# Row writes of the router in two pairs, two batches late, and the FFN weight copies behind the first scores

### What does this kernel compute?

```python
# x: 16 batches of 256 tokens of 256 numbers; context: 16 x 77 tokens of 192
xn = layernorm(x)
q = xn @ Wq + lora(xn)                 # 16 heads of 64
k, v = projections of the first 73 context tokens (with lora), 4 more through Wk_ipa, Wv_ipa
out = softmax(q k' / 8) v + softmax(q k_ipa' / 8) v_ipa
x = x + out @ Wo + bo + lora(out)
x2 = layernorm(x)
top_w, top_idx = top 2 of 8 experts by x2 @ gate_w, weights by softmax
x = x + sum over the 2 experts of top_w * (silu(x2 @ w1[e]) @ w2[e])
```

### What was edited?

The row buffer's source `x2n` gets a buffer of its own instead of sharing `xn`, so that ScalarE's `normalise_x(b+2)` need not wait for `row_low` and moves from between the last `ot` evictions to behind the first `exp`. GpSimd writes the rows of batch b-2 in body b: one pair of transfers between the two shifts, the other pair behind the first `normalise`; `row_low` and `weigh_picks` change their place, and the weight subtraction moves up to right behind the second `normalise`. ScalarE's two weight copies move from before `ot(b, 0)` to behind the first copy of scores; SyncE loads the weights of body b+1 as soon as those of b are split. VectorE does `place_rows` behind one `ot` eviction instead of two, and `q(b+1, 1)` ahead of the residual; `slot_i` is written only once the rows that used it before have been written.

```diff
-        x2n = xn
+        x2n = sb("x2n", [P, TPB, DM], F32)
# SyncE
-                    sp.wait_ge(fw_split, b)
...
                 if not last:
+                    sp.wait_ge(fw_split, b + 1)
+                    sp.dma_start(wstage[:], ffn_w[bass.ds(b + 1, 1)].rearrange("a p n -> (a p) n")).then_inc(fw_in, 16)
# GpSimd
                 shift(b, 0)
+                if settled:
+                    scatter(b - 2)
                 shift(b, 1)
                 normalise(b, 0)
+                if settled:
+                    scatter_pick(1)
                 if not first:
                     rstd_2(b - 1)
                 normalise(b, 1)
-                if not first:
-                    row_low(b - 1)
+                pool.wait_ge(fw_hi, b + 1)
+                fw = ...
+                pool.tensor_tensor(fw[1], wstage[:], fw[0], ALU.subtract).then_inc(fw_split, 1)
                 pool.wait_ge(xn_done, b + 1)
...
                 if not first:
                     router_gap(b - 1)
-                pool.wait_ge(fw_hi, b + 1)
-                fw = ...
-                pool.tensor_tensor(fw[1], wstage[:], fw[0], ALU.subtract).then_inc(fw_split, 1)
-                if not first:
+                    row_low(b - 1)
                     weigh_picks(b - 1)
-                    scatter(b - 1)
-                    scatter_pick(1)
# ScalarE
                 copy_scores(b, 0)
                 if not last:
                     xt(b + 1)
+                (the two weight copies)
                 copy_scores(b, 1)
                 exp(b, 0)
+                if x_left:
+                    normalise_x(b + 2)
...
                     row_high(b - 1)
-                (the two weight copies)
                 ot(b, 0)
-                ot(b, 1)
                 if not first:
                     gap_e(b - 1)
-                if x_left:
-                    act.wait_ge(row_lo, b + 1)
-                    normalise_x(b + 2)
-                ot(b, 2)
-                ot(b, 3)
+                for k in range(1, 4):
+                    ot(b, k)
# VectorE
+                dve.wait_ge(scattered, 64 * b + 16)
                 (slot_i)
...
                     q(b + 1, 0)
+                    q(b + 1, 1)
                 if not first:
                     residual(b - 1)
-                if not last:
-                    q(b + 1, 1)
                 sums(b, 1)
...
                 ot(b, 0)
-                ot(b, 1)
                 if not first:
                     place_rows(b - 1, chain)
-                ot(b, 2)
-                ot(b, 3)
+                for k in range(1, 4):
+                    ot(b, k)
```

More of the change, by code:

```diff
@@ L653, in body @@
                 if not first:
-                    sp.wait_ge(fw_split, b)
-                else:
-                    sp.wait_ge(ipa_split, 4)
-                sp.dma_start(wstage[:], ffn_w[b]).then_inc(fw_in, 16)
-                if not first:
                     store_x1(b - 1)
                 if not last:
+                    sp.wait_ge(fw_split, b + 1)
+                    sp.dma_start(wstage[:], ffn_w[bass.ds(b + 1, 1)].rearrange("a p n -> (a p) n")).then_inc(fw_in, 16)
                     sp.wait_ge(pv_mm, 4 * b + 4)
@@ L663, in body @@
                                  ).then_inc(vipa_in, 16)
+            sp.dma_start(wstage[:], ffn_w[0]).then_inc(fw_in, 16)
             body(0, True, False)
@@ L789, in scatter_pick, with body @@
                         row_words[:, t, :], None).then_inc(scattered, 16)
-            def body(b, first, last):
+            def body(b):
+                first, settled = isinstance(b, int) and b == 0, not (isinstance(b, int) and b < 2)
                 shift(b, 0)
+                if settled:
+                    scatter(b - 2)
                 shift(b, 1)
                 normalise(b, 0)
+                if settled:
+                    scatter_pick(1)
                 if not first:
@@ L797, in body @@
                 normalise(b, 1)
-                if not first:
-                    row_low(b - 1)
+                pool.wait_ge(fw_hi, b + 1)
+                fw = [ffnw[:, part, bass.ds(b, 1), :].rearrange("p e n -> p (e n)") for part in (0, 1)]
+                pool.tensor_tensor(fw[1], wstage[:], fw[0], ALU.subtract).then_inc(fw_split, 1)
                 pool.wait_ge(xn_done, b + 1)
@@ L805, in body @@
                     router_gap(b - 1)
-                pool.wait_ge(fw_hi, b + 1)
-                fw = [ffnw[:, part, bass.ds(b, 1), :].rearrange("p e n -> p (e n)") for part in (0, 1)]
-                pool.tensor_tensor(fw[1], wstage[:], fw[0], ALU.subtract).then_inc(fw_split, 1)
-                if not first:
+                    row_low(b - 1)
                     weigh_picks(b - 1)
-                    scatter(b - 1)
-                    scatter_pick(1)
             pool.wait_ge(misc_in, 32)
[L815 to L818, removed]
+            body(0)
+            body(1)
+            with pool.Fori(2, BATCH) as b:
+                body(b)
+            scatter(BATCH - 2)
+            scatter_pick(1)
             pool.wait_ge(fw_split, BATCH)
@@ L827, in _ @@
             rstd_2(BATCH - 1)
+            router_gap(BATCH - 1)
             row_low(BATCH - 1)
-            router_gap(BATCH - 1)
             weigh_picks(BATCH - 1)
@@ L958, in body @@
                     xt(b + 1)
+                act.wait_ge(fw_in, 16 * b + 16)
+                act.activation(wstage[:], wstage[:], ACT.Copy, scale=WSCALE).then_inc(fw_scaled, 1)
+                act.wait_ge(fw_scaled, b + 1)
+                act.activation(ffnw[:, 0, bass.ds(b, 1), :].rearrange("p e n -> p (e n)"), wstage[:], ACT.Copy
+                               ).then_inc(fw_hi, 1)
                 copy_scores(b, 1)
                 exp(b, 0)
+                if x_left:
+                    normalise_x(b + 2)
                 if not last:
```

### What did one profiled run look like?

The page is one execution under the profiler, slowest core; times in us unless marked ns, Lnnn a source line. Parts: engine busy times, 40 slices in busy tenths (PEclk is TensorE's granted clock), DMA queues, the critical chain, the costliest instruction groups (busy, mean ns, idle before and its releaser), DMA issues.

```text
span 828.6 us, 23021 instructions
## 1 busy us (share of the span) xinstructions
PE 695.4 (84%) x7980; PEld 580.9 (70%) x7981; DVE 528.4 (64%) x1226; ACT 449.2 (54%) x772; POOL 494.1 (60%) x584
## 2 busy tenths in 40 slices
PE   6757889799788789789799898864499999999994
PEld 2235777677677677677677776643398888888894
DVE  5955786686586586586586586573255555555552
ACT  1537775674675675675674675661244343443441
POOL 2227467667667667667668668666147555655565
PEclk9999999999999999999999999987599999999998
DMA  9901001101101101101101101101535556555450
GB/s 267 285 1 40 28 18 61 52 14 64 52 13 64 52 13 64 52 13 64 52 13 65 52 13 64 53 13 62 161 66 98 81 89 98 86 91 81 83 91 6
DMA packets 41676, 54.69 MB, mean 66 GB/s; under 512 B 6320, under 2 KB 36016, under 8 KB 41648
## 3 DMA queue, kind: packets, MB, share of 16 engines
q1 hardware_dynamic: 26176, 35.90, 14.8%
q0 software_dynamic: 14384, 17.33, 12.0%
q10 hardware_dynamic: 1088, 1.08, 0.4%
HBM read 30.36 MB, written 25.76 MB: 68 GB/s over the span
## 4 chain that ended last, share of the span: by engine, by line
PE 57%; ACT 14%; issue 13%; DVE 8%; DMA 2%; POOL 2%; SPq 1%; another core or an unknown queue 1%; POOLq 1%; ACTq 0%; DVEq 0%
PE ps L1321 46%; PE ps L1382 5%; ACT pt_s L873 4%; PE ps L1392 2%; ACT wstage L992 2%; ACT xn L935 2%; PE ps L439 2%; DVE ot_s L1073 2%; DMA out_x<-pt_s,token_of 1%; POOL out_x L413 1%; PE ps L1347 1%; ACT ot_s L873 1%; DVE picked L1227 1%; DVE prob L1114 1%; ACT row_words L944 1%
## 5 line engine op out<-in xcount | busy, mean ns | idle before, releaser
L413 POOL DMA_INDIRECT out_x<-pt_s,token_of x78 | 125.9, 1615 | 31.1 <-issue 30.2
L492 ACT ACTIVATE q_s<-ps 128x512 f32<-128x512 f32 x78 | 46.6, 597 | 132.6 <-PE ps L1321 132.1
L1321 PE MATMUL ps<-q_s,ffnw 128*128 128x256 f16 x936 | 110.0, 275 | 0.0
L1321 PE MATMUL ps<-ffnw,ot_s 128*128 x936 | 108.7, 273 | 0.1
L565 DVE TENSOR_TENSOR ot_s<-q_s,ot_s 128x512 f16<-128x512 f32 x78 | 54.0, 692 | 85.8 <-ACT ot_s L496 57.8
L1144 DVE TENSOR_REDUCE mx<-prob 128x16 f32<-128x1168 f32 x64 | 47.9, 790 | 95.3 <-ACT prob L913 90.9
L1321 PEld LDWEIGHTS ps<-ffnw,ot_s 128*128 128x128 f16 x936 | 90.2, 98 | 13.3 <-issue 1.9
L1321 PE MATMUL ps<-wo_s,ot_s 128*128 128x256 f16 x768 | 93.8, 281 | 5.4 <-DVE ot_s L1073 4.4
L1321 PEld LDWEIGHTS ps<-q_s,ffnw 128*128 x936 | 90.7, 99 | 10.7 <-issue 0.2
L731 POOL TENSOR_TENSOR prob<-prob,mx 128x1168 f32<-128x1168 f32 x64 | 77.6, 1235 | 31.0 <-DVE mx L1144 30.7
L1321 PE MATMUL ps<-xt_s,wq_s 128*128 128x256 f16 x768 | 89.0, 277 | 3.8 <-DVE xt_s L1073 1.9
(11 more groups left out here) (179 smaller groups left out, 1311.9 us busy)
## 6 DMA issues: line engine op xcount, KB each, us to landing
prob<-rows_dram SPq DMA_DIRECT2D x39, 264.0 KB
wstage<-in_ffn_w SPq DMA_DIRECT2D x16, 512.0 KB
x_sb<-in_x SPq DMA_DIRECT2D x4, 1024.0 KB, 11.8
out_x<-x_sb SPq DMA_DIRECT2D x16, 256.0 KB, 2.2
out_x<-pt_s,token_of POOLq DMA_INDIRECT x78
rows_dram<-wstage ACTq DMA_DIRECT2D x4, 264.0 KB
rows_dram<-wstage SPq DMA_DIRECT2D x4, 264.0 KB
pt_s<-in_wq SPq DMA_DIRECT2D x2, 512.0 KB, 4.4
```

The lines of the kernel that those rows point to most:

```text
L413: pool.indirect_dma_start(out_rows, bass.IndirectOffsetOnAxis(ap=token_of[:, j % UNROLL, c:c + 1], axis=0), y_sb[:, j % UNROLL, c, :], Non ...
L492: act.activation(h32[:, half, :], h_ps(j, half), ACT.Silu, scale=1 / WSCALE).then_inc(silu_done, 1)
L1321: last = pe.matmul(o, lhs(a, n), rhs(c, n), start=(i == 0), stop=(i == len(steps) - 1))
```

### How fast was the old version?

| | |
|---|---|
| time, median of 3 runs | 832.87 us (830.63 to 834.06) |
| the profiled execution: its time, its span | 830.35 us, 828.6 us |
| busy: TensorE, VectorE, GpSimd, ScalarE | 84%, 64%, 60%, 54% |
| TensorE's mean granted clock | 0.963 |
| TensorE's idle time before the score matmuls (line 1382) | 56.8 us in all, of it 31.3 ended by `slot_i` |
| from the scores of one batch to those of the next (403.58 to 436.14 us) | 32.56 us |
| the two ScalarE copies of weights in a body (lines 992 and 994) | 1.09 and 1.06 us |
| GpSimd row writes (line 787), all 64 | 63.2 us busy, 988 ns each |

### What happened to the run time?

New time over old: 0.954, so faster.

The changed kernel takes 794.0 us (793.02 to 794.9) where the kernel before took 831.75 us beside it: a ratio of 0.954, 95% interval 0.952 to 0.957. It is 4.6% faster, outside the predicted range.

The account below looks back on a forecast made before the run. TensorE was taken to bound the bodies. About 30 us less wait was doubted to stay a gain, because gaps would grow; 6 us of new waits less small gains at the end gave 837 us, range 812 to 850.

Parts of the forecast that it names:

- earlier scores run into a longer gap: Second scores at each body's head: if instructions arrive only at a set time, starting sooner lengthens the gap; no separate size.
- a time fixed from the head of the body: Last gap in the second scores: ends 9.80 us after TensorE came free in two bodies, as if instructions arrive only then.
- the saving of about 30 us: Head of each body: about 2.0 us less wait for the places in each of some 15 bodies, 30 us.
- The wait for the places: Head of each body, 2.25 us: VectorE's evictions queue behind ScalarE's weight copies; expected about 2.0 us less per body.
- TensorE waiting over 1 us for the second normalise: Transposes, bodies with shorter gaps: row writes behind the first normalise delay the second; 0.4 us per body lost, 14 bodies, 6 us.
- the later residual: VectorE's residual, moved later, pushes the same way as the added row writes, towards loss; no size of its own.
- The way to the other side: Second scores: gaps don't grow as the wait goes; 2.0 us less 0.6 of new waits over 15 bodies, 812 us.

### Why was the prediction wrong?

**The main cause.** The change takes two idle stretches from the head of every body at once: TensorE's wait for the places of the rows (29.4 us in thirteen bodies) and the gaps in its second scores (21.8 us). Moving the row writes removes the gaps (alone in the kernel before: 21.8 to 0 us); moving GpSimd's weight subtraction together with ScalarE's copies removes most of the wait (in the kernel before, without the rest of the change: 29.4 to 5.0 us). With both stretches gone TensorE is also busy 13.2 us less for the same matmuls: about half of it is the granted clock, which fell in five of the thirteen bodies before and in none after, and half the second scores, which the gaps no longer cut into pieces. New waits give back 28.8 us of the gain. Sum: 29.4 + 21.8 + 1.7 (a small wait for ScalarE's copy of the transposed rows, `x2t`, that went too) + 13.2 - 28.8 = 37.3 us, of the 37.4 us that the thirteen bodies became shorter; the time went from 831.75 to 794.0 us.

**The step that failed: "earlier scores run into a longer gap".** The prediction saw that the last gap ended 9.80 us after TensorE came free, in two bodies that ran their first scores at different speeds, and took this for a time fixed from the head of the body. So it let the gaps grow by what the wait lost, and counted the saving of about 30 us as given back. But the row writes, too, start at a fixed time behind the head in the kernel before, so its rows could not tell the two apart. When the writes were put back into the changed kernel, where they begin 0.8 us after TensorE comes free instead of 4.0, the gap ended 6.5 us after that moment but again 5.7 us behind the first write (5.8 before); when the writes alone were moved in the kernel before, the gaps vanished. Instead of growing by some 30 us, they went, 21.8 us. How the writes hold up TensorE there stays open: the profile says only "issue". Putting the load of the weights later left the gaps in place (time ratio 0.9986), and four writes in a row behind the first normalise made none, so neither the load nor a run of four by itself is enough. The Trainium skill (Runtime: NRT & Kernel Launch, section "Instruction fetch mechanics") states that an engine's sequencer fetches its next page of instructions through a DMA queue of its own. The trace does not bear out a fetch held up by the writes: with the writes put back into the changed kernel, it lists no packet of an instruction queue from 130 to 500 us, and every body there has its gaps.

**The wait for the places: right in size, with one of two causes missing.** The prediction expected about 2.0 us less per body because VectorE's evictions queue behind ScalarE's weight copies; 2.26 us went (29.4 / 13). The evictions did come late by them: with the copies alone moved, VectorE's small product `picked`, which gives the places, started 0.45 us before TensorE came free, where before it started 1.0 us after. But nothing was gained: 832.34 us, ratio 1.0055, with the wait still 2.25 us. `picked` now took 2.06 us (0.60 before), ending with GpSimd's subtraction of the weights, which ran beside it. With the subtraction moved too, `picked` took 0.18 us, the wait fell to 5.0 us in thirteen bodies and the time to 810.82 us (ratio 0.978). So the size came out partly by luck: the change moves the subtraction as well, which the prediction did not name. The Trainium skill (SBUF — State Buffer, section "SBUF: two separate sides") states that a VectorE operation with two inputs in SBUF and a GpSimd operation that reads SBUF take a shared port pair in turn, and that the later one blocks fully; `picked` has two such inputs, and the traces agree: 2.06 us beside the subtraction, 0.18 us without it.

**The new waits: one seen but counted too small, two not priced.** The prediction saw TensorE waiting over 1 us for the second normalise in bodies with short gaps, and counted 0.4 us per body, 6 us in all. It is 0.98 us in every body (12.8 us in thirteen). Two others were not priced: 0.85 us instead of 0.22 for VectorE's marks of the picked experts (`picks`), for which the matmuls of `rank` wait and which took 0.97 us beside `row_low` on GpSimd instead of 0.34; and 0.6 us for the low part of the queries, which VectorE writes behind the later residual. The latter was named without a size.

**The clock was not in the sum.** The trace before has it: the granted clock was 0.64 from 411.30 to 416.00 us, behind one body's gaps, and 0.65 from 436.14 to 441.00 us, behind a wait for the places. Moving the row writes alone brought 0.4%, the change without the moved writes 0.9%, both 4.6%. With either of these two parts alone the clock fell in nine of the thirteen bodies, more than the five before; with both it fell in none. In the thirteen bodies the whole change brings 21.2 us more than those two parts together (37.4 less 7.8 and 8.4, one execution each), and 18.7 us of that is TensorE's busy time (13.2 us less in the whole, 0.4 less and 5.9 more in the parts). The fall does not follow every idle stretch: with the copies and the subtraction moved alone, which brought 2.2%, the gaps were followed by a fall in 3 of 13 bodies, in the change with the writes put back in 9 of 13; what decides between them was not found.

The way to the other side that the prediction named, gaps that don't grow, came nearest, but it left the gaps at their length and put the time at 812 us.

Not tried alone: the separate buffer for `x2n`, VectorE's new order of queries and residual, and its `place_rows` one eviction earlier; so what took the last 5.0 us of the wait for the places is not shown.

### What carries over to other kernels?

When an event comes at a fixed time behind the start of a loop body, list everything else that stands at a fixed time in it, and move one thing before calling it the cause. When a short VectorE operation lasts several times its usual time, see what GpSimd runs beside it and whether both end together; moving the work ahead of it alone gained nothing here. Price two idle stretches of TensorE together, with the clock in the rows behind each: closing one may bring almost nothing while the other is left (here 0.4% with the gaps closed alone, 4.6% with both).

### What did the runs show of the hardware that was not expected?

- One VectorE product of 128 x 32 numbers took 0.18 us or 2.06 us (median of 16 bodies 2.061 us) by whether GpSimd's 128 x 1024 subtraction ran beside it. In the kernel before, where it started later beside the subtraction, it took 0.60 us; it ended 0.04 and 0.05 us behind the subtraction in the two bodies compared.
- Four indirect row writes from GpSimd beside the score matmuls went with gaps in TensorE's issue, the last, in those scores or the projection right behind them, ending 5.6 to 5.8 us behind the first write in 64 of 65 bodies of five kernels (4.9 us in the other), while TensorE had come free 6.5 to 9.9 us before that end; beside transposes, values and keys no such gap was seen.
- Behind idle stretches of 1.6 to 2.4 us (one wait, or the gaps of one body together) the granted clock fell to 0.64 to 0.71 over the next 5 to 6 us in some bodies, and in others of the same kernel not.
